# Attention and sixteen experts in one kernel: another order of the last experts, z written straight into the accumulator, and a last norm centred beside its root

**Trace summary.** One profiled execution on the slowest core, in us unless ns is written; L12 is line 12 of the kernel. 1 busy time (PEld: TensorE's weight loads), 2 busy tenths in 40 slices (PEclk: granted clock), 3 DMA queues, 4 the chain that ended last, 5 costly groups with the idle time before them and its releaser, 6 DMA issues.

```text
span 77.5 us, 1350 instructions; the slowest of 8 cores (75.5 to 77.5 us)
## 1 busy us (share of the span) xinstructions
PE 68.0 (88%) x379; PEld 50.8 (66%) x379; DVE 54.6 (70%) x143; ACT 42.9 (55%) x137; POOL 53.5 (69%) x52
## 2 busy tenths in 40 slices
PE   3998874999989999998999999999999999979500
PEld 1367652866547578785888888888888888856300
DVE  5308868699898272499999959988488877892320
ACT  4303668999799355696388788782743033313000
POOL 7990199999999999999929999999994000000030
PEclk9999999999999999998888999999999999999997
DMA  0747989999999999899999979989897100000001
GB/s 0 226 99 213 216 285 279 352 354 288 329 362 294 314 195 216 307 375 232 233 312 355 355 256 340 303 290 357 284 390 273 61 4 0 0 0 0 0 0 68
DMA packets 6470, 17.08 MB, mean 220 GB/s; under 512 B 768, under 2 KB 1296, under 8 KB 6464
## 3 DMA queue, kind: packets, MB, share of 16 engines
q1 hardware_dynamic: 6224, 16.76, 70.3%
q10 hardware_dynamic: 240, 0.25, 1.1%
HBM read 16.84 MB, written 0.16 MB: 219 GB/s over the span
## 4 chain that ended last, share of the span: by engine, by line
PE 47%; POOL 35%; issue 7%; DVE 6%; POOLq 1%; ACT 1%; DVEq 0%
PE bank L481 22%; PE bank L509 19%; POOL up_lo L951 15%; POOL up_hi L944 8%; PE bank L502 5%; POOL bias_split L937 2%; POOL v_slots L920 1%; POOL bias_rows L932 1%; POOL bias_split L935 1%; POOLq L80 1%; DVE gate L807 1%; POOL rstd L959 1%; POOL cen L918 1%; POOL bias_rows L909 1%; DVE bank L835 1%
## 5 line engine op out<-in xcount | busy, mean ns | idle before, releaser
L951 POOL TENSOR_TENSOR up_lo<-w_up,up_hi 128x1024 fp32r<-128x1024 f32 x16 | 37.7, 2380 | 1.8 <-ACT up_hi L547 1.4
L509 PE MATMUL bank<-w_dn,hid_t 128*128 128x256 f32 x64 | 16.7, 389 | 0.5 <-ACT hid_t L667 0.5
L509 PEld LDWEIGHTS bank<-w_dn,hid_t 128*128 128x128 f32 x64 | 12.2, 193 | 3.2 <-ACT hid_t L667 1.2
L667 ACT ACTIVATE hid_t<-bank 128x256 f32<-128x256 f32 x16 | 5.9, 384 | 14.5 <-PE bank L502 14.5
L609 ACT ACTIVATE probs<-bank,neg_max 128x128 f32<-128x128 f32 x32 | 11.2, 391 | 0.3 <-DVE neg_max L746 0.3
L481 PE MATMUL bank<-up_hi,zT_hi 128*128 128x512 f32 x32 | 11.4, 436 | 0.0
L823 DVE SCALAR_TENSOR_TENSOR hid<-up,scores,bank 128x256 f32<-128x256 f32 x16 | 7.7, 479 | 4.5 <-DVE up L853 2.4
L547 ACT ACTIVATE up_hi<-w_up 128x1024 fp32r<-128x1024 f32 x10 | 10.5, 1050 | 0.3 <-DMA w_up<-in_w_up 0.3
L481 PE MATMUL bank<-up_lo,zT_hi 128*128 128x512 f32 x32 | 10.3, 404 | 0.0
L481 PE MATMUL bank<-up_hi,zT_lo 128*128 128x512 f32 x32 | 10.2, 401 | 0.0
L963 POOL TENSOR_TENSOR var_eps<-y_mv,root_consts 128x1 f32<-128x1 f32 x1 | 0.2, 190 | 14.5 <-DVE y_mv L803 14.5
(11 more groups left out here) (127 smaller groups left out, 103.7 us busy)
## 6 DMA issues: line engine op xcount, KB each, us to landing
w_up<-in_w_up SPq DMA_DIRECT2D x16, 512.0 KB, 14.5
w_dn<-in_w_dn SPq DMA_DIRECT2D x16, 256.0 KB, 16.1
bias<-bias_kept SPq DMA_DIRECT2D x6, 512.0 KB, 17.6
w_q<-in_w_q SPq DMA_DIRECT2D x1, 256.0 KB, 3.8
w_o_t<-in_w_o_t SPq DMA_DIRECT2D x1, 256.0 KB, 4.4
xT<-in_x_t SPq DMA_DIRECT2D x1, 192.0 KB, 3.4
kv_tab<-in_kv_tab ACTq DMA_DIRECT2D x1, 152.0 KB, 3.6
late_tab<-in_late_tab SPq DMA_DIRECT2D x1, 152.0 KB, 4.8
```

Source lines behind the costliest of these rows:

```text
L509: m = pe.matmul(b_acc[:, 0:C], hid_t[e % 2][:, c, :], w_dn[e][:, c, :], start=False, stop=e == E - 1 and c == CC - 1)
L951: pool.tensor_tensor(up_lo[e][:, :, :], w_up[e][:, :, :], up_hi[e][:, :, :].bitcast(F32), ALU.subtract).then_inc(s["up_split"], 1)
```

**Old kernel.**

| what | value |
|---|---|
| time, median of 3 runs | 80.14 us (79.95 to 81.01) |
| the profiled execution | 79.32 us; its span on the slowest core, 7: 77.5 us |
| spans of the eight cores | 75.5 to 77.5 us |
| TensorE busy | 68.0 us, 88% of the span |
| GpSimd, VectorE, ScalarE busy | 53.5, 54.6, 42.9 us |
| gate-up matmuls (line 481), 128x512 | 404 to 436 ns each, by term |
| down matmuls (line 509), 128x256 | 389 ns each |
| splitting off the low weights (line 951, GpSimd) | 2380 ns each, 16 of them |

**Reference program.**

```python
x = _layernorm(x + _L0_attn_ref(x, wq, wk, wv, wo))      # (1, 1024, 256)
# the experts, E = 16, D = 256, TOP_K = 4
logits = x @ router_weight.T + router_bias
top_val, top_idx = jax.lax.top_k(logits, TOP_K)
router_scores = zeros_like(logits).at[rows, top_idx].set(softmax(top_val))
gate_up = jnp.einsum('th,ehd->etd', x, gate_up_proj) + gate_up_proj_bias[:, None, :]
gate, up = gate_up[..., ::2], gate_up[..., 1::2]
gate = jnp.minimum(gate, 7.0)
up = jnp.clip(up, -7.0, 7.0)
glu = gate * sigmoid(gate * 1.702)
out = jnp.einsum('etd,edh->eth', (up + 1.0) * glu, down_proj) + down_proj_bias[:, None, :]
out = (out * router_scores.T[:, :, None]).sum(axis=0)
x = _layernorm(x + out)
```

**Modification.**

1. TensorE makes five gate-up products before the first turn, not four; experts up to 7 are then turned five products behind, and the distance falls to two for the last ones.
2. At the end, products 14 and 15 stand one behind the other, and the turn of 13 and the down products 12 and 13 follow behind product 15. VectorE makes hidden tile 14 between the two biases of expert 15.
3. z is no longer written to SBUF and added by a matmul with the identity: ScalarE writes it into the accumulator bank, which the down products add to. The accumulator and the gelu change banks.
4. GpSimd makes the first norm's root ahead of the rounding of weight tile 5, not behind it.
5. ScalarE's copies of turned tiles and its roundings of weights stand in a fixed table, beside the gelus.
6. The last norm: a third, prepared group of statistics brings epsilon into the variance, so that GpSimd's addition drops out; VectorE subtracts the mean while GpSimd makes the root, and multiplies in an instruction of its own.

```diff
-                return GU if x < 7 else GU - 1 if x < 9 else LAG
+                return GU + 1 if x < 8 else GU if x < 10 else GU - 1 if x < 12 else LAG
...
-                pe.matmul(b_acc[:, 0:C], ident, z[:, :], start=True, stop=False)
...
-            gate_up(0)
-            for e in range(1, GU):
+            for e in range(GU + 1):
                 gate_up(e)
-            add_input()
             pe.wait_ge(s["scores_ready"], 1)
             pe.transpose(b_scores, scores[:, :], ident).then_inc(s["scores_transposed"], 1)
-            for e in range(GU, E):
+            for e in range(GU + 1, E - 1):
                 for d in turned_before(e):
                     transpose_hidden(d)
                 gate_up(e)
-                for d in turned_before(e):
-                    down(d)
-
+                if e < E - 2:
+                    for d in turned_before(e):
+                        down(d)
+
+            gate_up(E - 1)
+            transpose_hidden(E - 3)
+            down(E - 4)
+            down(E - 3)
             transpose_hidden(E - 2)
+            add_down_bias()
+            transpose_hidden(E - 1)
             down(E - 2)
-            transpose_hidden(E - 1)
-            add_down_bias()
             down(E - 1)
...
-            act.activation(z[:, :].rearrange("p (c n) -> p c n", c=CC), z_rows, ACT.Copy, scale=rstd[:, :]).then_inc(s["z_ready"], 1)
+            act.activation(b_acc[:, 0:C].rearrange("p (c n) -> p c n", c=CC), z_rows, ACT.Copy, scale=rstd[:, :]).then_inc(s["z_ready"], 1)
...
-            def copied_before(e):
-
-                if e >= GU + 1:
-                    return turned_before(e + (2 if e == GU + 1 else 1)) if e != GU + 2 else ()
-                return range(e - 2, e - 1) if e >= 3 else ()
+            rounded = {2: 8, 3: 9, 4: 10, 5: 11, 7: 12, 8: 13, 10: 14, 11: 15}
+            copied_before = {4: (2,), 10: (8,), 12: (9, 10), 13: (11, 12), 15: (13,)}
+            copied_behind = {2: (1,), 5: (3, 4), 7: (5,), 8: (6, 7)}
...
             for e in range(1, E):
-                for d in copied_before(e) if e < E - 1 else (E - 2,):
+                for d in copied_before.get(e, ()):
                     copy_hidden(d)
                 glu(e)
-                if HIGH_POOL + HIGH_EARLY <= e + HIGH_LEAD < E:
-                    up_high(e + HIGH_LEAD)
+                for d in copied_behind.get(e, ()):
+                    copy_hidden(d)
+                if e in rounded:
+                    up_high(rounded[e])
+            copy_hidden(E - 2)
             copy_hidden(E - 1)
...
+                dve.tensor_scalar(y_centred[:, :], x, mv[:, 0:1], None, ALU.subtract).then_inc(s["y_centred"], 1)
+                dve.wait_ge(s["y_centred"], 1)
                 dve.wait_ge(rstd_ready, 1)
-                dve.tensor_scalar(to[:, :], x, mv[:, 0:1], rs[:, :], ALU.subtract, ALU.mult).then_inc(ready, 1)
+                dve.tensor_scalar(to[:, :], y_centred[:, :], rs[:, :], None, ALU.mult).then_inc(ready, 1)
...
-            for e in range(1, E):
+            for e in range(1, E - 1):
                 bounded(e)
-                if e >= AHEAD - 1:
+                if AHEAD - 1 <= e < E - 2:
                     hidden(e)
+            add_gate_bias(E - 1)
+            hidden(E - 2)
+            bound_gate(E - 1)
+            add_up_bias(E - 1)
+            bound_up(E - 1)
+            hidden(E - 1)
...
+            pool.memset(y_stats[:, 6:8], 0.0)
+            pool.memset(y_stats[:, 8:9], C * EPS).then_inc(s["eps_ready"], 1)
...
-            for e in range(HIGH_POOL):
-                up_high(e)
-                if e < ROOT_AT:
-                    up_low(e)
-            pool.wait_ge(s["var_eps_ready"], 1)
-            pool.tensor_tensor(rstd[:, :], var_eps[:, 0:1], c_minus_half, ALU.pow).then_inc(s["rstd_ready"], 1)
-            for e in range(ROOT_AT, E):
+            for e in range(E):
+                if e == ROOT_AT:
+                    pool.wait_ge(s["var_eps_ready"], 1)
+                    pool.tensor_tensor(rstd[:, :], var_eps[:, 0:1], c_minus_half, ALU.pow).then_inc(s["rstd_ready"], 1)
+                if e < HIGH_POOL:
+                    up_high(e)
                 up_low(e)
             pool.wait_ge(s["y_mv_ready"], 1)
-            pool.tensor_tensor(var_eps[:, 1:2], y_mv[:, 1:2], c_eps, ALU.add).then_inc(s["y_var_eps_ready"], 1)
-            pool.wait_ge(s["y_var_eps_ready"], 1)
-            pool.tensor_tensor(y_rstd[:, :], var_eps[:, 1:2], c_minus_half, ALU.pow).then_inc(s["y_rstd_ready"], 1)
+            pool.tensor_tensor(y_rstd[:, :], y_mv[:, 1:2], c_minus_half, ALU.pow).then_inc(s["y_rstd_ready"], 1)
```

More of the change, by code:

```diff
@@ L45 @@
 DOWN_EARLY = 6
-HIGH_LEAD = 6
 DOWN_LAG = 5
@@ L101, in build @@
         act_set = sb("act_set", [P, 1])
-        root_consts = sb("root_consts", [P, 2])
-        c_eps, c_minus_half = root_consts[:, 0:1], root_consts[:, 1:2]
+        c_minus_half = sb("c_minus_half", [P, 1])[:, :]
         z_sq = sb("z_sq", [P, CC, P])
         turn_tab = sb("turn_tab", [P, CC, P + E])
-        var_eps = sb("var_eps", [P, 2])
+        var_eps = sb("var_eps", [P, 1])
         z_var = sb("z_var", [P, 1])
@@ L111, in build @@
         rstd = sb("rstd", [P, 1])
-        z = sb("z", [P, C])
+        y_stats = sb("y_stats", [P, 9])
         zT = sb("zT", [P, CC, P])
@@ L163, in build @@
         hid_t = [sb(f"hid_t{i}", [P, CC, P]) for i in range(2)]
-        y_stats = sb("y_stats", [P, 6])
         y_mv = sb("y_mv", [P, 2])
         y_rstd = sb("y_rstd", [P, 1])
-        y_out = gate[0]
+        y_out, y_centred = gate
         up_hi.append(sb(f"up_hi{E - 1}", [P, CC, 2 * D], F32R))
@@ L185, in build @@
         b_wo = [bank[6][:, 0:C], bank[7][:, 0:C]]
-        b_resid, b_scores, b_glu = bank[5][:, 0:P], bank[1][:, P:2 * P], bank[5][:, 0:D]
+        b_resid, b_scores, b_glu = bank[5][:, 0:P], bank[1][:, P:2 * P], bank[4][:, 0:D]
         b_proj = [bank[3][:, 0:P], bank[4][:, 0:P]]
@@ L196, in build @@
         b_ht = bank[0:2]
-        b_acc = bank[4]
+        b_acc = bank[5]
         top_idx = bank[1][:, E:E + 8].bitcast(U32)
@@ L207, in build @@
             "den_inv_ready", "den_ready", "den_rows_ready", "den_spread", "o_t_ready", "proj_done", "slots_zero",
-            "z_turned", "turn_tab_ready", "z_var_ready", "var_eps_ready", "y_var_eps_ready", "rstd_ready", "z_ready",
+            "z_turned", "turn_tab_ready", "z_var_ready", "var_eps_ready", "eps_ready", "rstd_ready", "z_ready",
             "zT_hi_ready", "zT_lo_ready", "zT_ready", "logits_part", "logits_ready",
@@ L213, in build @@
             "glu_ready", "hid_ready", "hid_transposed", "hid_t_ready", "down_done",
-            "y_stats_ready", "y_mv_ready", "y_rstd_ready", "y_out_ready")}
+            "y_stats_ready", "y_mv_ready", "y_rstd_ready", "y_centred", "y_out_ready")}
         up_in = [ctx.enter_context(nc.semaphore(f"up_in{e}")) for e in range(E)]
@@ L505, in down @@
             def down(e):
+                if e == 0:
+                    pe.wait_ge(s["z_ready"], 1)
                 pe.wait_ge(s["hid_t_ready"], e + 1)
@@ L509, in down @@
                     m = pe.matmul(b_acc[:, 0:C], hid_t[e % 2][:, c, :], w_dn[e][:, c, :], start=False,
-                                  stop=e == E - 1 and c == CC - 1)
+                                  stop=e == E - 1 and c == CC - 1, skip_group_check=True)
                 m.then_inc(s["down_done"], 1)
-            def add_input():
-                pe.wait_ge(s["z_ready"], 1)
-                pe.matmul(b_acc[:, 0:C], ident, z[:, :], start=True, stop=False)
             def add_down_bias():
@@ L521, in add_down_bias @@
                 pe.wait_ge(s["scores_t_ready"], 1)
-                pe.matmul(b_acc[:, 0:C], scores_t[:, :], down_b[:, :], start=False, stop=False)
-            gate_up(0)
-            for e in range(1, GU):
+                pe.matmul(b_acc[:, 0:C], scores_t[:, :], down_b[:, :], start=False, stop=False, skip_group_check=True)
+            for e in range(GU + 1):
                 gate_up(e)
-            add_input()
             pe.wait_ge(s["scores_ready"], 1)
             pe.transpose(b_scores, scores[:, :], ident).then_inc(s["scores_transposed"], 1)
-            for e in range(GU, E):
+            for e in range(GU + 1, E - 1):
                 for d in turned_before(e):
@@ L800, in layer_norm @@
                 stats_ready, mv_ready, rstd_ready, ready = (s[n] for n in names)
-                dve.bn_stats(st[:, :], x).then_inc(stats_ready, 1)
+                dve.bn_stats(st[:, 0:6], x).then_inc(stats_ready, 1)
                 dve.wait_ge(stats_ready, 1)
+                dve.wait_ge(s["eps_ready"], 1)
                 dve.bn_aggr(mv[:, :], st[:, :]).then_inc(mv_ready, 1)
                 dve.wait_ge(mv_ready, 1)
+                dve.tensor_scalar(y_centred[:, :], x, mv[:, 0:1], None, ALU.subtract).then_inc(s["y_centred"], 1)
+                dve.wait_ge(s["y_centred"], 1)
                 dve.wait_ge(rstd_ready, 1)
```

(12 more changed lines are left out.)

**Forecast.** The prediction took TensorE to bound the expert phase from about 36 us, the other engines staying ahead. Start 1.1, end 0.6 and last norm 0.4 us gave 2.1 us off 80.14: 78.0 us, range 77.2 to 79.0.

**Effect.** Faster: a run takes 0.85% less time than it did.

The changed kernel takes 79.65 us (median of 20 runs, 78.74 to 86.74) and the kernel before 80.2 us (median of 20, 79.77 to 86.25) in the same comparison. The ratio is 0.9915, with a 95% interval of 0.9888 to 0.9942: faster by 0.85%, where 2.7% had been forecast. The execution that was profiled took 80.13 us, above that median, so the waits on its slowest core are larger than in a typical one.

A forecast was written before the change was run, and what follows sets the result against it.

The forecast's parts named there:

- The root of the first norm comes 0.6 us sooner.: Start of the expert phase: GpSimd starts the root before rounding one more weight tile, about 0.6 us sooner than at 31.18.
- Five products ahead and no z product: 1.1 us, and the rings of buffers leave the other engines ahead.: TensorE before its first turn: fifth product fills the wait, z product goes, about 1.1 us less; VectorE and ScalarE stay ahead.
- a slow restart and a lower clock: TensorE before its first turn: slow restart after 0.37 us idle; z product a little over 0.43 us at the clock there.
- The z product.: TensorE ahead of its first turn: the product that adds z, about 0.43 us or a little more, is gone.
- The new end of the last experts: 0.6 us.: TensorE's last products: 1.07 us lost on copies now, 0.4 us expected in the new order, so 0.6 us gained.
- The last norm: 0.4 us.: End of the phase: epsilon's addition (0.19 us and a hand-over) drops out, subtraction runs beside the root: about 0.4 us.
- The strongest way to no gain: Through later turns, product 8 or 9 waits for split weights, or TensorE's clock falls: 2 us and more, giving 80.3 us.
- the sum: Whole change: 1.1 + 0.6 + 0.4 = 2.1 us off 80.14.

**Why the prediction was wrong.**

The forecast was 78.0 us; 79.65 were measured. The main cause: a transfer came too late for the new order. It brings the biases of experts 10 and 11 (one tile of 512 KB), which VectorE adds to their gate-up products. Before, it landed at 54.08 us on the slowest core and was used at 55.86, right behind its product: 1.8 us to spare, and 1.1 to 2.8 over the eight cores, so it had never ended a wait. After the change VectorE was ready for it 2.6 us earlier on that core, at 53.30 (1.3 us earlier in the mean of the eight), but it landed 2.0 us later, at 56.05 (1.6 us later in the mean). The change moved the use; why the tile also landed later isn't shown: the order of the transfers is the same. Over the cores of the seven profiled kernels that have this order, the tile landed between 50.9 and 56.1 us. Six of the eight cores used the tile late, by an amount that differs from core to core, and the time is that of the slowest. In the changed kernel a core that isn't held takes 37.7 us from the start of its first hidden tile to the end of its last output; those that VectorE's wait held for some 1 us or more took 38.8 to 41.1. With all transfers kept, but experts 10 to 13 reading bias tiles that had landed, every core took 37.7 us and the kernel 0.9765 of the kernel before (with wrong biases for these experts). With that one transfer moved ahead of the weights of expert 14, and nothing left out, it took 77.46 us, where the change took 78.28 beside it.

Step by step:

- *The root of the first norm comes 0.6 us sooner.* Right for the core it was read from: from the first copy of the projected rows to the first hidden tile it went from 7.27 to 6.70 us. Over the eight cores the mean went only from 6.99 to 6.78, as four of them had 6.71 to 6.76 already.
- *Five products ahead and no z product: 1.1 us, and the rings of buffers leave the other engines ahead.* This is the step that failed, in two ways. First, the transfers. The buffers did leave the other engines ahead (one core's TensorE waited 0.27 us for a bank, near 37 us), but the argument listed buffers and engines only and never asked when the transfers land: the late bias tile cost up to 3.4 us on a core and more than ate the gain. Second, the size. Of the 1.1 us, 0.43 for the z product and 0.37 of waiting stand in rows; the other 0.3, for a slow restart and a lower clock, was not worked out. It was read from a core whose TensorE had a granted clock of 0.86 from 33 to 43 us; six cores before had no such clock, and three of the six no wait. On these six the step as written brought nothing: they took 38.88 us before, 37.73 with the change and no late bias, and of the 1.15 between them the new end and the last norm make 1.14. With the order up to product 13 put back as before, cores took 37.71. What held it back is ScalarE's new fixed order: the copies of turned tiles 9 and 10 stand behind a gelu and a rounding of 1.04 us, which holds TensorE 0.27 us even on clean cores and up to 0.96 us on late ones. With these copies moved ahead of the rounding as well cores took 37.18. So five products ahead, without the z product, are worth some 0.5 us, half of the forecast, and the change as written gave that back by its copies.
- *The z product.* By itself worth nothing: with four products ahead and no z product, TensorE waited 0.40 to 0.58 us for the first hidden tile instead. It was counted as work saved, where VectorE's hidden tile ends the path. It can pay only together with the fifth product, and is part of the 0.5 us there; the fifth product with z kept was not run.
- *The new end of the last experts: 0.6 us.* From the end of the last gate-up product to the norm's statistics it took 4.54 us before and 4.93 after, with 1.08 us more work (a turn and a down product) moved behind that product: 4.54 + 1.08 − 4.93 = 0.69 us less, on every core. Right.
- *The last norm: 0.4 us.* From the start of the statistics to the end of the output it took 2.21 us before and 1.76 after: 0.45 us less, on every core. Right.
- *The strongest way to no gain* named split weights that come late or a lower clock. GpSimd's wait for ScalarE did grow, from 1.4 to 5.6 us on the slowest core, but behind the bias tile, not of itself (2.7 us with the bias wait gone on a clean core), and products 8 and 9 never waited for it. Nor did TensorE without a pause get a lower clock: in the profiles of the changed kernel and its variants the granted clock is 1.00 from 33 to 43 us on every core. The clock did fall, on one core, behind the 2.0 us in which TensorE waited for a hidden tile. It followed the lost time and made it longer, 1.1 us in product 12 alone.

That the sum comes near is luck. The core from which it was read would, without a late tile, have gone from 46.70 us (from the first copy of the projected rows to the last output) to 44.43, 2.27 us less against the 2.1 forecast; it took 47.81. But 0.55 of the 2.27 is what this core took longer before than the six at full clock, and after the change no core had that lower clock; 0.57 is the root, which has no term of its own in the sum; and the five products gave nothing. On a core at full clock, 1.15 us and what the root gives would be left.

What stays open: the copies alone, moved ahead of the rounding, gave 0.9743 of the kernel before (0.9638 to 0.9849), as much as taking the bias wait away, though bias tiles were still up to 1.45 us late in that profile. By the cores the order gives some 0.5 us and swallows 0.35 us or more of a late tile's wait; the unaltered change was not run beside it on that chip, so how late its tile would be there isn't known. Open is also why the tile landed later after the change than before.

**What to carry to other kernels.**

An order that pulls one engine's work forward moves the deadline of every transfer that feeds it: list, for each, when it is used now and how long the trace says that it waited unnoticed, and move the one with the least to spare together with the work. A transfer that lands in time shows no wait, so the absence of a wait before is no margin; the margin is its use less its landing, and the landing is its issue plus the time to landing that the trace gives (35.11 + 18.97 = 54.08 us here, for a use at 55.86). Take it from every core, and set it against the spread of the landings as well as against the time by which the work moves. And in a static order of a shared engine, put the short instruction that the critical engine waits for ahead of the long one that has microseconds to spare; read the forecast from a typical core as well as from the slowest.

**What the runs showed of the hardware.**

- The same transfer in the same place of the queue held VectorE for under 0.2 us on two cores and for up to 2.85 us on the others in one execution of the changed kernel. It had been issued at 36.5 us on the slowest core and took 19.54 us to land, at 310 GB/s around 55 us. One place in the queue (512 KB and 256 KB ahead of it or behind it) was enough to end the wait on all eight cores. The Trainium skill, DMA: Bandwidth & Descriptors, section Queues, rings and completion order, says that each of the transfer engines takes its descriptors in the order of the ring; the runs agree, in that the move brought the landing forward from 53.9 to 51.0 us in the mean of the eight cores.
- What a wait of VectorE costs depends on what TensorE feels of it. With the bias tile of experts 10 and 11 moved forward, 2.4 us of waiting for that of experts 12 and 13 cost 0.3 us; in the unaltered change 2.2 us of waiting for that of experts 10 and 11 cost 2.26 us.
- In the profile after, TensorE's clock fell amid the experts on one core only, behind 2.00 us without work: in the 40 slices of the page the granted clock shows 5 and 6 where it had been 9, and 5 tenths is the lower of the two levels, 1.2 GHz. On a core that waited 1.4 us, in another execution of the changed kernel, the mean was 0.999 over the whole span.

The line of the page after with those slices, next to that of TensorE:

```profile
PE   3998874999989999999999999999719999999800
...
PEclk9999999999999999999999999999995699999999
```

The Trainium skill, TensorE: Matmul & The Clock Gate, Part 1, says that the throttled state is the default and that activity releases it; this trace agrees, in that the fall stands right behind the one stretch of 2 us without work and ends with work going on. Not every lower clock follows idle time: before the change cores 6 and 7 had a granted clock of 0.81 from 35 to 42 us with TensorE busy for 7.00 and 6.63 of these seven, and cores 4 and 5 beside them had 1.00.

- The last norm's second VectorE instruction, now from SBUF with one factor, took 0.35 us, against 0.54 us for the fused one that read PSUM, and the one that subtracts (0.48 us) ended before GpSimd's root of 0.56 us did.
